# Tile 0's rows gathered on TensorE from three bf16 parts instead of f32 rows, with one-hots built in pairs

### What is the reference?

```python
x = x + _L0_xattn_ref(_layernorm(x), ctx, Wq, bq, Wk, bk, Wv, bv)    # softmax attention over 77 rows
# ffn on xn = _layernorm(x), then x + ffn
logits = xn @ gate_w + gate_b
scores = softmax(logits)
topk_s, topk_i = jax.lax.top_k(scores, 2)
wf = dispatch.reshape(-1, 8)             # the score where chosen, else 0
out = zeros_like(xf)
for i in range(8):
    wi = wf[:, i:i + 1]
    h = relu(xf * wi @ w1[i] + b1[i])
    y = h @ w2[i] + b2[i]
    out = where(wi > 0, y, out)
```

### Which lines change?

`slot_iota` holds each slot number twice in a row, as pairs for two token tiles, so that one DVE instruction of 1,024 f16 elements builds all one-hots directly from the rank (a rank of 128 or more meets no slot). During the router, ACT copies x1 from PSUM as bf16, PE takes that part off in PSUM with a negative identity, ACT copies the rest, and so on, three parts in all; tile 0 is then gathered by 24 bf16 matmuls instead of 8 f32 ones. POOL takes over `zd` and splits the mean. DVE builds `own_hot` and `home_hot` one after the other, ahead of `src_row`. The late slots and scales come from one set of 8 matmuls with its own one-hot `late_hot`. The order around tiles 1 and 2 changes.

```diff
-        lo_iota = sb("lo_iota", [P, P], F16)
+        slot_iota = sb("slot_iota", [P, T // 2, P, 2], F16)
-        WARM_START, WARM_CTX, WARM_WQ, WARM_ROUTER, WARM_RANK, WARM_OWN, WARM_HOME = 28, 9, 5, 80, 28, 6, 8
+        WARM_START, WARM_CTX, WARM_WQ, WARM_ROUTER, WARM_PART, WARM_RANK, WARM_HOME, WARM_TURN = 28, 9, 5, 24, 5, 22, 6, 5
 # POOL
+            split(rows[:, :, :, EXT].rearrange("p b i -> p (b i)"), x_part[:, :, :, D], mean_rest).then_inc(mean_parts_ready, 1)
+            pool.wait_ge(top_ready, T)
+            pool.tensor_tensor(zd[:, :, :], top[:, :, :], top[:, :, 0].unsqueeze(2).to_broadcast([P, T, 8]),
+                               ALU.subtract).then_inc(zd_ready, 1)
...
-            pool.wait_ge(lo_ready, 1)
-            for t in range(T - POOL_HOT, T):
-                ins = pool.tensor_scalar(lo_hot[:, t, :], lo_iota[:, :], lo[:, t:t + 1], None, ALU.is_equal)
 # ACT
+            def keep_part(k, part):
+                return act.copy(x_part[:, 2 * k:2 * k + 2, part, 0:D],
+                                bank[4 + k][:, 0:2 * EXT].rearrange("p (i d) -> p i d", i=2)[:, :, 0:D])
+            for k in range(2 * B):
+                keep_part(k, 0).then_inc(high_ready, 1)
+            for k in range(2 * B):
+                act.wait_ge(high_gone, k + 1)
+                keep_part(k, 1).then_inc(mid_ready, 1)
             act.wait_ge(zd_ready, 1)
             act.activation(ez[:, :, :], zd[:, :, :], ACT.Exp).then_inc(ez_ready, 1)
+            for k in range(2 * B):
+                act.wait_ge(mid_gone, k + 1)
+                keep_part(k, 2).then_inc(low_ready, 1)
...
-            for t in ACT_HOME:
-                act.mul(home_hot[:, t, :], lo_hot[:, t, :], own[:, t, 0:1]).then_inc(act_home_ready, 1)
 # DVE, once the rank is there
-            dve.tensor_single_scalar(lo[:, :], rtok[:, :], P - 1, ALU.bitwise_and).then_inc(lo_ready, 1)
-            dve.scalar_tensor_tensor(out=own_token[:, :, :], in0=over_e(rtok[:, :], S), scalar=float(P), in1=chosen_token[:, :, :],
-                                     op0=ALU.is_lt, op1=ALU.mult).then_inc(own_token_ready, 1)
-            for t in range(T - POOL_HOT):
-                ins = dve.tensor_scalar(lo_hot[:, t, :], lo_iota[:, :], lo[:, t:t + 1], None, ALU.is_equal)
+            dve.tensor_tensor(own_hot[:, :, :, :], slot_iota[:, :, :, :], over_slots(rank16), ALU.is_equal).then_inc(own_hot_ready, 1)
+            dve.tensor_tensor(home_hot[:, :, :, :], own_hot[:, :, :, :], over_slots(chosen_first), ALU.mult).then_inc(home_hot_ready, 1)
             dve.wait_ge(own_ps, 1)
             dve.tensor_scalar(src_row[:, 0:S], own_slot, -1.0, 0.0, ALU.add, ALU.max).then_inc(src_ready, 1)
...
+                dve.tensor_tensor(late_hot[:, :, :, :], slot_iota[:, :, :, :], over_slots(lo16), ALU.is_equal)
...
                 if j == 0:
+                    relu_half(0)
                     scale_rows(1)
-                    relu_half(0)
-                    late_rows()
+                    late_hits(hit_at)
                 elif j == 1:
                     scale_rows(2)
+                    late_rows()
+                    dve.wait_ge(xsT_ps, 2)
+                    relu_half(1)
+                    scale_rows(3)
                     late_goals()
-                    dve.wait_ge(xsT_ps, 2)
-                    scale_rows(3)
-                    relu_half(1)
                     late_table()
 # PE
             keep_warm(WARM_ROUTER, bank[2])
+            def take_off(k, part):
+                pe.matmul(bank[4 + k][:, 0:2 * EXT].rearrange("p (i d) -> p i d", i=2)[:, :, 0:D], neg_ident[:, :],
+                          x_part[:, 2 * k:2 * k + 2, part, 0:D], start=False, stop=True, skip_group_check=True).then_inc(
+                              high_gone if part == 0 else mid_gone, 1)
+            for k in range(2 * B):
+                pe.wait_ge(high_ready, k + 1)
+                take_off(k, 0)
+                keep_warm(WARM_PART, bank[2])
+            for k in range(2 * B):
+                pe.wait_ge(mid_ready, k + 1)
+                take_off(k, 1)
+                keep_warm(WARM_PART, bank[2])
             pe.wait_ge(chosen_ready, 1)                 # the rank's matmuls follow
...
-                    ins = pe.matmul(home_bank, home_hot[:, t, :], rows[:, t // I, t % I, 0:EXT + 1],
-                                    start=t == HOME_ORDER[0], stop=t == HOME_ORDER[-1])
+                    for k in range(3):
+                        ins = pe.matmul(home_bank, home_hot[:, t // 2, :, t % 2], x_part[:, t, k, :],
+                                        start=t == 0 and k == 0, stop=t == T - 1 and k == 2)
...
                 if j == 0:
                     turn_x(0)
+                    keep_warm(WARM_TURN, bank[0])
                     layer1(0)
-                    late_slots()
                     layer2(0)
-                    late_scales()
                 elif j == 1:
-                    turn_x(2)
+                    late_slots()
                     layer1(1)
+                    turn_x(2)
```

More of the change, by code:

```diff
@@ L125, in xattn_moe_kernel @@
         moved = sb("moved", [P, T])
[L126 to L130, removed]
+        chosen_token, chosen_first = sb("chosen_token", [P, T, S], F16), sb("chosen_first", [P, T], F16)
+        rank16, lo16 = sb("rank16", [P, T], F16), sb("lo16", [P, T], F16)
+        own_hot, home_hot, late_hot = (sb(n, [P, T // 2, P, 2], F16) for n in ("own_hot", "home_hot", "late_hot"))
+        own_scale = sb("own_scale", [P, T, 3, S], BF16)
+        hit, hit_part = sb("hit", [P, T, T], BF16), sb("hit_part", [P, T, 5, T], BF16)
+        scale, token_part, rest = sb("scale", [P, T]), sb("token_part", [P, T, 5], BF16), sb("rest", [P, T])
+        scale_part = token_part[:, :, 2:]
+        mean_rest = sb("mean_rest", [P, T])
+        late_row = sb("late_row", [P, T])
         slot_scale = sb("slot_scale", [P, J])
-        lo_hot = sb("lo_hot", [P, T, P], F16)
         src_row, dst_row = sb("src_row", [P, J], U32), sb("dst_row", [P, J], U32)
@@ L135, in xattn_moe_kernel @@
         b2_wide = sb("b2_wide", [P, E, D])
-        home_hot = sb("home_hot", [P, T, P])
+        x_part = sb("x_part", [P, T, 3, D + 1], BF16)
+        neg_ident = sb("neg_ident", [P, P], BF16)
         gat = sb("gat", [P, J, ROW])
@@ L171, in xattn_moe_kernel @@
         rows_stored = sem("rows_stored")
[L172 to L175, removed]
+        own_ps, own_scale_ready, own_scale_ps = (sem(n) for n in ("own_ps", "own_scale_ready", "own_scale_ps"))
+        hit_ready, late_ps = sem("hit_ready"), sem("late_ps")
         src_ready, dst_ready, table_ready = sem("src_ready"), sem("dst_ready"), sem("table_ready")
         late_src_ready = sem("late_src_ready")
-        own_ready, act_home_ready, dve_home_ready, home_ps = (sem(n) for n in (
-            "own_ready", "act_home_ready", "dve_home_ready", "home_ps"))
+        home_hot_ready, home_ps = sem("home_hot_ready"), sem("home_ps")
+        neg_ident_ready, mean_parts_ready = sem("neg_ident_ready"), sem("mean_parts_ready")
+        high_ready, high_gone, mid_ready, mid_gone, low_ready = (sem(n) for n in (
+            "high_ready", "high_gone", "mid_ready", "mid_gone", "low_ready"))
         gathered = [sem(f"gathered{k}") for k in range(RING)]
@@ L307, in _ @@
                                pattern=[[-1, P]], channel_multiplier=1).then_inc(centre_ready, 1)
+            pool.memset(neg_ident[:, :], 0.0).then_inc(neg_ident_ready, 1)
+            pool.wait_ge(neg_ident_ready, 1)
+            pool.affine_select(out=neg_ident[:, :], in_=neg_ident[:, :], compare_op=ALU.not_equal, fill=-1.0, base=0,
+                               pattern=[[-1, P]], channel_multiplier=1).then_inc(neg_ident_ready, 1)
             pool.memset(bv_wide[:, D:], 0.0).then_inc(bv_pad_ready, 1)
@@ L328, in _ @@
             pool.memset(chosen[:, T, :], 0.0)
[L329 to L333, removed]
+            for at, pattern, base, step_p in (
+                    (slot_iota[:, :, :, :], [[0, T // 2], [1, P], [0, 2]], 0, 0), (e_iota[:, :], [[1, E]], 0, 0),
+                    (j_iota[:, :], [[1, T]], S, 0), (j_less_e[:, :, :], [[1, T], [-1, E]], S - 1, 0), (thr[:, :], [[P, T]], P, 0),
+                    (token[:, :].rearrange("p (b i) -> p b i", b=B), [[SQ, B], [1, I]], 1, I),
+                    (token_part[:, :, 0].rearrange("p (b i) -> p b i", b=B), [[SQ, B], [0, I]], 0, I),
+                    (token_part[:, :, 1].rearrange("p (b i) -> p b i", b=B), [[0, B], [1, I]], 1, 0)):
                 last = pool.iota(at, pattern=pattern, base=base, channel_multiplier=step_p,
@@ L338, in _, with split @@
                 inverse_root(varp2, rstd2, b, B + b + 1)
+            def split(value, parts, spare):
+                step(pool.tensor_copy(parts[:, :, 0], value))
+                pool.wait_ge(pool_chain, made[0])
+                step(pool.tensor_tensor(parts[:, :, 1], value, parts[:, :, 0], ALU.subtract))
```

(141 more changed lines are left out.)

12 lines of the change are left out of this document (4 added, 8 removed).

### What did one profiled run look like?

One profiled execution on the slowest core, in us unless ns is written; L12 is line 12 of the kernel. 1 busy time (PEld: TensorE's weight loads), 2 busy tenths in 40 slices (PEclk: granted clock), 3 DMA queues, 4 the chain that ended last, 5 costly groups with the idle time before them and its releaser, 6 DMA issues.

```text
span 54.3 us, 1508 instructions
## 1 busy us (share of the span) xinstructions
PE 45.9 (85%) x477; PEld 43.4 (80%) x477; DVE 33.9 (62%) x184; ACT 20.2 (37%) x73; POOL 28.0 (52%) x55
## 2 busy tenths in 40 slices
PE   1999979999999997959978999999999999984000
PEld 1999768899999995949948999999999897973000
DVE  0009898446489699797973859996674576372000
ACT  4602446679366101009304363255145154500000
POOL 4700778000005901590966777477777775574720
PEclk9999999999999999999999999999999999999995
DMA  0399359999999969308522212237751221001110
GB/s 0 96 288 211 35 107 411 326 297 357 396 320 294 296 258 381 106 0 236 157 52 52 52 52 64 62 98 239 249 165 52 59 66 51 27 27 45 37 46 18
DMA packets 9290, 8.26 MB, mean 152 GB/s; under 512 B 1428, under 2 KB 7199, under 8 KB 9277
## 3 DMA queue, kind: packets, MB, share of 16 engines
q1 hardware_dynamic: 7784, 6.10, 37.5%
q0 software_dynamic: 608, 1.16, 8.3%
q10 hardware_dynamic: 885, 0.84, 4.5%
HBM read 6.22 MB, written 1.22 MB: 137 GB/s over the span
## 4 chain that ended last, share of the span: by engine, by line
PE 46%; DVE 16%; issue 10%; DVEq 7%; DMA 6%; POOL 4%; SPq 3%; ACT 2%; POOLq 0%; ACTq 0%
PE bank L1005 12%; PE bank L1039 9%; DMA bq_sb<-in_L_xattn_bq 6%; DVEq L210 5%; PE bank L890 4%; PE bank L979 4%; PE bank L931 4%; DVE lo_hot L695 2%; POOL out L370 2%; DVE top_at L646 2%; DVE hT L781 2%; POOL rstd L319 2%; PE bank L996 2%; PE bank L937 2%; PE bank L884 2%
## 5 line engine op out<-in xcount | busy, mean ns | idle before, releaser
L854 PE MATMUL bank<-ones_bf 128*128 128x128 bf16 x164 | 12.1, 239 | 1.2 <-POOL ones_bf L299 1.2
L854 PEld LDWEIGHTS bank<-ones_bf 128*128 128x128 bf16 x164 | 11.2, 109 | 1.2 <-POOL ones_bf L299 1.2
L370 POOL DMA_INDIRECT out<-y_sb,dst_row x10 | 9.9, 989 | 4.5 <-issue 2.4
L1039 PE MATMUL bank<-w_sb,hT 128*128 128x128 f32 (+1 forms) x80 | 10.9, 278 | 0.3
L365 POOL DMA_INDIRECT gat<-token_rows,src_row x9 | 8.9, 988 | 4.2 <-issue 2.1
L1039 PEld LDWEIGHTS bank<-w_sb,hT 128*128 128x128 f32 x80 | 9.8, 191 | 0.7 <-issue 0.7
L319 POOL TENSOR_TENSOR rstd<-varp,half 128x4 f32<-128x4 f32 x4 | 4.1, 1032 | 11.2 <-DVE varp L612 7.6
L781 DVE TENSOR_SCALAR hT<-bank,b1T 128x128 f32<-128x128 f32 x20 | 6.1, 344 | 3.8 <-PE bank L1005 3.1
L1005 PE MATMUL bank<-xsT,w_sb 128*128 128x128 f32 x56 | 7.3, 277 | 0.4 <-ACT xsT L479 0.4
L1005 PEld LDWEIGHTS bank<-xsT,w_sb 128*128 128x128 f32 x56 | 6.8, 192 | 0.5 <-ACT xsT L479 0.5
L485 ACT ACTIVATE hT<-bank,b1T 128x128 f32<-128x128 f32 x20 | 6.3, 367 | 2.4 <-PE bank L1005 1.5
(11 more groups left out here) (154 smaller groups left out, 71.8 us busy)
## 6 DMA issues: line engine op xcount, KB each, us to landing
w_sb<-in_L_ffn_w SPq DMA_DIRECT2D x9, 256.0 KB, 7.4
w_sb<-in_L_ffn_w SPq DMA_DIRECT2D x1, 1024.0 KB, 8.5
w_sb<-in_L_ffn_w SPq DMA_DIRECT2D x1, 768.0 KB, 5.0
w_more<-w_sb SPq DMA_DIRECT2D x3, 256.0 KB, 2.7
token_rows<-rows ACTq DMA_DIRECT2D x2, 276.0 KB, 5.0
x_sb<-in_x SPq DMA_DIRECT2D x2, 256.0 KB, 3.7
b_wide<-in_L_ffn_b SPq DMA_DIRECT2D x1, 512.0 KB, 8.1
out<-y_sb,dst_row POOLq DMA_INDIRECT x10, 2.5
```

What stands on the lines that cost most here:

```text
L370: pool.indirect_dma_start(out_dram, bass.IndirectOffsetOnAxis(dst_row[:, j:j + 1], 0), y_sb[:, j, :], None, bounds_check=N - 1, oob_is_err ...
L854: pe.matmul(to[:, 0:P], ones_bf[:, :], ones_bf[:, :], start=True, stop=True)
L1039: ins = pe.matmul(y_bank[j % 2][:, 0:D], hT[:, j % 2, c], w2_of(j, e, c), start=c == 0, stop=c == C - 1)
```

### How long did it take before?

| what | value |
|---|---|
| time, median of 3 | 56.11 us (56.0 to 56.17) |
| the profiled execution's own time | 56.02 us |
| its span | 54.3 us |
| granted TensorE clock, mean | 0.988 |
| PE busy | 45.9 us (85%) |
| DVE busy | 33.9 us (62%) |
| POOL busy | 28.0 us (52%) |
| ACT busy | 20.2 us (37%) |
| share of PE in the chain that ended last | 46% |
| share of DVE in it | 16% |

### What was expected?

The prediction took one chain from the rank through tile 0's scaled rows, then PE nearly without a gap to 41 us, as the bound. A gain of 0.65 minus 0.35, or 0.3 us, gave 55.8 us, range 54.9 to 56.7.

### Did it help?

New time over old: 1.1396, so slower.

The changed kernel took 65.06 us (median of 6, 63.72 to 65.83) against 56.12 us for the kernel before: a ratio of 1.1396, 95% interval 1.1343 to 1.1449. It is slower by 14%; a gain of 0.3 us was forecast. The profiled execution took 65.13 us, with a span of 63.4 us and a mean granted clock of 0.904, against 56.02, 54.3 and 0.988. (Some executions of several kernels here run a few per cent long throughout, the profiled one of the changed kernel among them; the ratios compare the others only, for the changed kernel 63.72 and 64.18 us, mean 63.95.)

The account below looks back on a forecast made before the run.

Parts of the forecast that it names:

- the sum: Tile 0's rows 0.65 us earlier, minus about 0.35 lost at the first tiles: a gain of 0.3 us.
- the list of what the change adds: From the router on: ACT's part can start at 18.36; PE's subtractions move the rank's first matmul 0.4 us later.
- its strongest risk: One-hots: DVE doesn't run f16 pairs at double rate; two cost 2.3 us, time 56.8 us; chance of slower overall 0.25.
- The gain at tile 0: Tile 0's scaled rows start at 26.8 us, 0.65 earlier, with DVE instead of PE as the last wait.
- What the first tiles give back: At tiles 1 and 2, PE's wait with one late set saved: about 0.35 us of tile 0's gain lost.
- a saved set of matmuls: One late set of matmuls no longer needed around the first tiles, saving 0.2 us.
- the wait for the turned rows of tile 2: Tile 2 is turned behind layer 1 of tile 1, so PE waits about 0.4 us for the copy.
- The premise that tile 0 moves the end: From the rank on, one chain: what moves tile 0 moves the end, unless the first tiles give it back.

### Why was the prediction wrong?

**The main cause was never in the sum.** The change is 14% slower (ratio 1.1396; 65.06 us against 56.12) because of one constant. The pair table `slot_iota` is made by a POOL iota that writes 512 innermost runs of two equal elements; it takes 5.75 us. It starts at 8.33 us, while DVE normalizes the second batch of x. One DVE instruction of that, f32 from SBUF to SBUF, took 5.79 us in place of 0.34 and went on when the iota ended. Attention waits for those rows. With that iota alone put into the kernel before, unread, the time was 64.34 us (ratio 1.1428); with the changed kernel's iota issued after the normalizing the kernel took 56.5 (1.0044); with the same values written at the same place by two iotas with innermost runs of 128, it took 56.35 (1.002). Three runs, one cause.

**The lower clock is a third to nearly half of the loss.** TensorE stood still for 4.31 us behind the DVE stall. Its granted clock was 0.51 from 14 to 24 us, the level of 1.2 GHz, where it had been 1.00. With 74 matmuls of ones run in the stall, the clock stayed at 1.00 and the time was 61.35 us instead of 65.06. That is 3.7 us between the medians, 2.6 against 63.95 us, the mean of the two executions that the ratio compares, and 4.0 in attention between the two traces. The 5.2 us that remain above 56.12 are the stall.

**The step that failed** was the list of what the change adds. It followed the path from the router on and took all that lies ahead, POOL's constants with it, at no cost, without a reason. With the pair table's iota alone added, the kernel before lost those 14%. The profile before has POOL idle from 9.3 to 16.93 us. That showed that POOL had room, not that DVE could work beside it. And nothing gave the iota's price: the 0.27 us of the old 128-element iota would have put 1,024 at about 1 us, which is what they cost in a row (0.99 us measured), a sixth of what they cost as pairs. The bound to look for was a new long POOL instruction beside DVE work that attention waits for.

**The prediction named another mechanism as its strongest risk, and that one didn't come.** It was that DVE wouldn't run the f16 pairs at double rate. It did: 1,024 elements took 0.73 and 0.69 us, against the estimates of 0.65 at double and 1.17 at single rate. The Trainium skill ("VectorE: DVE Perf Modes", section "What auto-detection actually checks") says that a two-source operation reaches the double mode when every tensor has 16 bits and step one. These durations agree with it: the pairs give the repeated rank an innermost step of one.

**The gain at tile 0 was right, and so was its mechanism.** The forecast was that two f16 one-hots and bf16 matmuls bring tile 0's scaled rows to 26.8 us, with DVE's small operations and no longer PE as the last wait. With the pair table written by two iotas with long runs, the rank's first matmul started at 22.08 us (22.0 forecast), and tile 0's scaled rows at 26.66 (26.8 forecast, 27.45 before): 0.79 us gained, 0.65 forecast. They followed DVE's operation before them without a wait for PE. The 24 bf16 matmuls took 1.76 us, not 1.4, which cost nothing there.

**What the first tiles give back was mis-sized**, by a factor of three. 0.35 us was forecast, and the terms named for it, a wait of 0.4 less 0.2 for a saved set of matmuls, give only 0.2; the scaling of tile 1 behind a ReLU had no price. With the two iotas a lead of 0.79 us at layer 2 of tile 0 is a lag of 0.27 at layer 2 of tile 1, 1.06 in all. The prediction had seen the wait for the turned rows of tile 2 (0.36 measured), but the tiles are also tied to DVE, which has more to do there: a third one-hot instruction of 0.68 us and the scaling of tile 1 behind a ReLU. With tile 2 turned ahead again that wait went and one of 0.33 us for DVE's scaled rows of tile 3 came, with no measurable change of the time (0.9996, interval 0.9953 to 1.0039). So without the iota the change is worth nothing that can be measured (0.9989 to 1.0051), where 0.3 us of gain (0.5%) was forecast. How the 1.06 us divides among DVE's instructions was not tested.

**The premise that tile 0 moves the end holds only in part.** With the two iotas, the chain that ended last no longer goes through PE but through POOL's gathers and scatters (POOL 26%, PE 23%; before 4% and 46%), back to the first gather. That one started at 25.64 us against 25.81, so of tile 0's 0.79 us this path got 0.17. With tile 2 turned ahead the chain went through PE again (55%), at no shorter time: by these traces two paths of nearly equal length. No run shortened POOL's, so how much of the missing gain it accounts for stays open.

### What carries over to other kernels?

Price every new instruction of a change where it stands, set-up constants too: ask what runs beside it on the engines that it may hold up, not only whether its own engine has time. Write a POOL iota so that its innermost run is long, as several strided iotas if need be, and put long POOL instructions where DVE isn't scaling from SBUF to SBUF. A stall ahead of TensorE is paid twice when the clock falls behind it. And before counting a gain at one tile, ask which other path to the end is nearly as long.

### What did the runs show of the hardware?

- An iota's cost on POOL depends on its pattern: 0.83 ns for each further element in a row (256 took 0.35 us, 1,024 took 0.99), 11 ns for each further pair of equal values (128 pairs 1.53 us, 512 pairs 5.75). With innermost runs of 128 and stride two, 512 elements took 0.75 and 0.83 us beside DVE's normalizing.
- A DVE instruction that scales 128x128 f32 from SBUF to SBUF waited for a whole iota that had begun: 5,793 ns in place of 342. A DVE product of two SBUF inputs, beside the same iota made later, took its usual 0.48 us, and so did a reciprocal of 4 elements from SBUF to SBUF with 0.17. The Trainium skill ("SBUF — State Buffer", section "Who interferes with whom") says that a DVE instruction in a two-port mode and a GpSimd instruction exclude each other for the whole instruction of the one that came first, and that a DVE instruction with two SBUF inputs contends only with a GpSimd instruction that reads SBUF. Both agree with these rows, since an iota only writes. That the scaling instruction was in such a mode is inferred from its wait, not shown.
- 4.31 us of stillness on TensorE were followed by a granted clock of 0.51 over the next 10 us, although it was busy for 9.78 of them; with matmuls of ones in the gap it stayed at 1.00.
